# Kernel-feature contexts of two node tiles to two halves of the partitions, and key sums by additions

## What was changed

The 65th column of `HV` goes, and `proj` loses its zero half. Each context product of an even tile goes to partitions 0 to 63 of the PSUM bank, that of an odd tile to 64 to 127; the two halves are added by a matmul with a stacked pair of identities (`twin`) in place of the transpose. The keys are added over the tiles in pairs by four VectorE additions of 125x512 per head, and four matmuls by a column of ones finish the sum. ScalarE scales the keys of tiles 7 to 9 in place of VectorE. The tiles `KS` and `twin` lie in a part of `FT` that is free by then.

```
-                pool.memset(k.HV[:, :, :, DH0:DH0 + 1], 1.0).then_inc(ones, 1)
...
-                dve.memset(k.proj[:], 0.0).then_inc(copied, 1)
...
-                for j in range(2):
-                    half = slice(DH0 * j, DH0 * (j + 1))
-                    dve.tensor_copy(k.proj[half, j, :], k.PS[half, 7, 0:M0]).then_inc(copied, 1)
+                dve.tensor_copy(k.proj[:], k.PS[:, 7, 0:M0])
...
+        room = k.FT[:, 0, :]
+        KS = room[0:PT, 0:4 * M0].rearrange("p (b i m) -> p b i m", b=2, i=2)
+        twin = room[:, 4 * M0:4 * M0 + DH0]
...
-        CTX = k.PS[0:DH0 + 1, 6, 0:M0]
+        CTX = k.PS[:, 6, 0:M0]
...
                 def context(h):
                     for t in range(NT):
-                        if t in (0, 4, 7):
-                            pe.wait_ge(s["kp"], G5 * h + {0: 3, 4: 4, 7: 5}[t])
-                        mm = pe.matmul(CTX, k.HV[:, t, h, :], KP[:, t, :], start=(t == 0), stop=(t == NT - 1))
+                        if t in (0, 4):
+                            pe.wait_ge(s["kp"], 4 * h + {0: 3, 4: 4}[t])
+                        if t == 7:
+                            pe.wait_ge(s["late"], h + 1)
+                        half = slice(DH0 * (t % 2), DH0 * (t % 2 + 1))
+                        mm = pe.matmul(CTX[half, :], k.HV[:, t, h, :], KP[:, t, :], start=(t < 2), stop=(t >= NT - 2))
                     mm.then_inc(s["ctx"], 1)
 
                 def turn_context(h):
                     pe.wait_ge(s["ct"], h + 1)
+                    pe.wait_ge(s["ks"], h + 1)
+                    pe.wait_ge(s["twin"], 2)
                     for m in range(2):
-                        mm = pe.transpose(CTXT[:, m, :], CT1[:, m * 128:(m + 1) * 128], k.ident[0:DH0 + 1, 0:DH0 + 1])
+                        pe.matmul(CTXT[:, m, 0:DH0], CT1[:, m * 128:(m + 1) * 128], twin, start=True, stop=True)
+                    for m in range(2):
+                        for i in range(2):
+                            mm = pe.matmul(CTXT[:, m, DH0:DH0 + 1], KS[:, h % 2, i, m * 128:(m + 1) * 128], k.ones[0:PT, 0:1],
+                                           start=(i == 0), stop=(i == 1))
                     mm.then_inc(s["ctT"], 1)
...
+                def late_keys(h):
...
+                    for t in range(7, NT):
+                        ins = act.activation(KP[:, t, :], QE[:, place(h), t, :], ACT.Identity, bias=eps[0:PT, :], scale=SK[:, t:t + 1])
+                    ins.then_inc(s["late"], 1)
...
-                    for t in range(*((0, 4), (4, 7), (7, 10))[part]):
+                    for t in range(*((0, 4), (4, 7))[part]):
                         ins = dve.tensor_scalar(KP[:, t, :], QE[:, place(h), t, :], SK[:, t:t + 1], EPS0, ALU.mult, ALU.add)
                     ins.then_inc(s["kp"], 3 if part == 0 else 1)
+                    dve.wait_ge(s["kp"], 4 * h + 3 + part)
+
+                def key_sums(h, part):
+
+                    for t in range(*((2, 4), (4, 10))[part], 2):
...
+                        ins = dve.tensor_tensor(KS[:, h % 2], KP[:, 0:2, :] if t == 2 else KS[:, h % 2], KP[:, t:t + 2, :], ALU.add)
+                        ins.then_inc(s["sums" if t < NT - 2 else "ks"], 1)
...
-                            if g >= 2:
+                            if g in (2, 3):
                                 keys(h, g - 2)
+                            if g == 3:
+                                key_sums(h, 0)
+                        key_sums(h, 1)
                         if h >= 1:
                             finish(h - 1)
```

More of the change, by code:

```diff
@@ L604, in opening @@
     kept = k.features_kept = [k.lasting_sem(f"features_kept{i}") for i in range(2)]
-    folds, affine, gained, rows, plain, squared, summed, ones = (
-        k.sem(f"heads_{s}") for s in ("folds", "affine", "gained", "rows", "plain", "squared", "summed", "ones"))
-    loaded, proj_turned, copied = (k.sem(f"proj_{s}") for s in ("loaded", "turned", "copied"))
+    folds, affine, gained, rows, plain, squared, summed = (
+        k.sem(f"heads_{s}") for s in ("folds", "affine", "gained", "rows", "plain", "squared", "summed"))
+    loaded, proj_turned = (k.sem(f"proj_{s}") for s in ("loaded", "turned"))
     k.edges_placed = k.lasting_sem("edges_placed")
@@ L784, in _ @@
                 dve.wait_ge(proj_turned, 1)
-                dve.wait_ge(copied, 1)
-                for j in range(2):
-                    half = slice(DH0 * j, DH0 * (j + 1))
-                    dve.tensor_copy(k.proj[half, j, :], k.PS[half, 7, 0:M0]).then_inc(copied, 1)
+                dve.tensor_copy(k.proj[:], k.PS[:, 7, 0:M0])
                 for t in range(NT - 7, NT):
@@ L890, in favor @@
     names = ("u", "max", "bias", "peak", "peakT", "top", "spread", "shift", "decay", "q", "kp", "turned", "qt", "ctx", "ct",
-             "ctT", "cx", "ot", "otT", "num", "rden", "tmp", "added", "eps")
+             "ctT", "cx", "ot", "otT", "num", "rden", "tmp", "added", "eps", "ks", "sums", "late", "twin")
     s = {n: k.sem(f"fav_{n}") for n in names}
@@ L897, in favor @@
         QE, KP, QT = sb("fav_QE", [PT, 4, NT, M0]), sb("fav_KP", [PT, NT, M0]), sb("fav_QT", [128, 2, 2, N])
-        CT1, OT, CX, eps = sb("fav_CT", [DH0 + 1, M0]), sb("fav_OT", [DH0 + 1, N]), sb("fav_CX", [128, 2, DH0 + 1]), sb("fav_eps", [128, 1])
+        room = k.FT[:, 0, :]
+        KS = room[0:PT, 0:4 * M0].rearrange("p (b i m) -> p b i m", b=2, i=2)
+        twin = room[:, 4 * M0:4 * M0 + DH0]
+        CT1, OT, CX, eps = sb("fav_CT", [128, M0]), sb("fav_OT", [DH0 + 1, N]), sb("fav_CX", [128, 2, DH0 + 1]), sb("fav_eps", [128, 1])
         RM, NB, SK = sb("fav_RM", [PT, 4, NT]), sb("fav_NB", [PT, 4, NT]), sb("fav_SK", [PT, NT])
@@ L934, in score @@
                             mm = pe.matmul(U(score_bank(p, g, i))[:, t % 2, :], k.FT[half, p, t * PT:(t + 1) * PT],
-                                           k.proj[half, i, :], start=True, stop=True)
+                                           k.proj[half, :], start=True, stop=True)
                     mm.then_inc(s["u"], 1)
@@ L1036, in decay @@
                     if h >= 1:
-                        act.wait_ge(s["kp"], G5 * h)
+                        act.wait_ge(s["kp"], 4 * h)
                     act.activation(SK[:], RM[:, place(h), :], ACT.Exp, scale=SC, bias=NK[:, h % 2:h % 2 + 1])\
                         .then_inc(s["decay"], 1)
+                def late_keys(h):
+                    act.wait_ge(s["decay"], h + 1)
+                    if h >= 1:
+                        act.wait_ge(s["ctx"], h)
+                        act.wait_ge(s["ks"], h)
+                    for t in range(7, NT):
+                        ins = act.activation(KP[:, t, :], QE[:, place(h), t, :], ACT.Identity, bias=eps[0:PT, :], scale=SK[:, t:t + 1])
+                    ins.then_inc(s["late"], 1)
                 def store_context(h):
@@ L1073, in _ @@
                                 keep_output(h - 1)
+                            if g == 2:
+                                late_keys(h)
                         store_context(h)
@@ L1106, in keys @@
                             dve.wait_ge(s["ctx"], h)
-                    for t in range(*((0, 4), (4, 7), (7, 10))[part]):
+                    for t in range(*((0, 4), (4, 7))[part]):
                         ins = dve.tensor_scalar(KP[:, t, :], QE[:, place(h), t, :], SK[:, t:t + 1], EPS0, ALU.mult, ALU.add)
                     ins.then_inc(s["kp"], 3 if part == 0 else 1)
+                    dve.wait_ge(s["kp"], 4 * h + 3 + part)
+                def key_sums(h, part):
+                    for t in range(*((2, 4), (4, 10))[part], 2):
+                        if t == 2 and h >= 2:
+                            dve.wait_ge(s["ctT"], h - 1)
+                        if t > 2:
+                            dve.wait_ge(s["sums"], 3 * h + t // 2 - 1)
+                        if t == 6:
+                            dve.wait_ge(s["late"], h + 1)
+                        ins = dve.tensor_tensor(KS[:, h % 2], KP[:, 0:2, :] if t == 2 else KS[:, h % 2], KP[:, t:t + 2, :], ALU.add)
+                        ins.then_inc(s["sums" if t < NT - 2 else "ks"], 1)
                 def finish(h):
@@ L1128, in _ @@
                     dve.wait_ge(s["q"], 2 * G5 * (p + 1))
+                    if p == 0:
+                        for i in range(2):
+                            half = slice(DH0 * i, DH0 * (i + 1))
+                            dve.tensor_copy(twin[half, :], k.ident[half, half]).then_inc(s["twin"], 1)
                     for i in range(2):
@@ L2658, in program @@
                 with ExitStack() as c2:
-                    k.HV = c2.enter_context(nc.sbuf_tensor("HV", [PT, NT, HEADS0, DH0 + 1], F32))
-                    k.proj = c2.enter_context(nc.sbuf_tensor("proj", [128, 2, M0], F32))
+                    k.HV = c2.enter_context(nc.sbuf_tensor("HV", [PT, NT, HEADS0, DH0], F32))
+                    k.proj = c2.enter_context(nc.sbuf_tensor("proj", [128, M0], F32))
```

## The program it belongs to

```
def _softmax_features(x, proj, is_query):
    xn = x * d ** (-0.25)
    u = jnp.einsum('bhnd,md->bhnm', xn, proj)
    diag = 0.5 * jnp.sum(jnp.square(xn), axis=-1, keepdims=True)
    stab = max of u over m (queries), over n and m (keys)
    return ratio * (jnp.exp(u - diag - stab) + EPS)

qkv = layernorm(x).reshape(B, N, H, Dh).transpose(0, 2, 1, 3)
q_p = _softmax_features(qkv, proj, is_query=True)
k_p = _softmax_features(qkv, proj, is_query=False)
k_sum = jnp.sum(k_p, axis=-2)
d_inv = 1.0 / jnp.einsum('bhnm,bhm->bhn', q_p, k_sum)
ctx = jnp.einsum('bhnm,bhnd->bhmd', k_p, qkv)
attn = jnp.einsum('bhnm,bhmd,bhn->bhnd', q_p, ctx, d_inv)
x = x + attn
```

## Where the time went without the edit

| what | value |
|---|---|
| time, median of 3 runs | 1809.42 us |
| the profiled execution: time, span | 1812.39 us, 1810.6 us |
| PE busy in the whole span | 1598.2 us, 88% |
| DVE, ACT, POOL busy | 946.3 us, 664.1 us, 360.6 us |
| matmuls of the context, L962, first and last start | 135.9 us, 313.5 us |
| issues of the scatter, L273 | 160, mean 1218 ns |

### Profiler output for the unedited kernel

One profiled execution on the slowest core, in us unless ns is written; L12 is line 12 of the kernel. 1 busy time (PEld: TensorE's weight loads), 2 busy tenths in 40 slices (PEclk: granted clock), 3 DMA queues, 4 the chain that ended last, 5 costly groups with the idle time before them and its releaser, 6 DMA issues. The chain is left out here.

```text
span 1810.6 us, 18893 instructions
## 1 busy us (share of the span) xinstructions
PE 1598.2 (88%) x6298; PEld 973.5 (54%) x6299; DVE 946.3 (52%) x1881; ACT 664.1 (37%) x1253; POOL 360.6 (20%) x308
## 2 busy tenths in 40 slices
PE   6979999599899999399999499998888799986798
PEld 4545555356565555266665266655344366744464
DVE  7854554899983222311111467655677645566132
ACT  3455554654331111021111233424788743321121
POOL 0477777000000000144443000000000000000354
PEclk9979999799999999599999799999999999998899
DMA  6110000200303331834442831012010100055564
GB/s 180 35 36 2 2 2 2 73 1 1 85 1 102 106 102 56 259 111 128 127 131 85 235 76 50 19 54 58 28 36 8 60 8 28 29 176 189 138 173 124
DMA packets 91316, 140.98 MB, mean 78 GB/s; under 512 B 49480, under 2 KB 61756, under 8 KB 90988
## 3 DMA queue, kind: packets, MB, share of 16 engines
q1 hardware_dynamic: 53190, 92.31, 17.3%
q0 software_dynamic: 34912, 47.66, 10.1%
q10 hardware_dynamic: 3136, 0.01, 0.2%
HBM read 109.35 MB, written 34.10 MB: 79 GB/s over the span
## 5 line engine op out<-in xcount | busy, mean ns | idle before, releaser
L1590 POOL DMA_INDIRECT moe_ring<-normal_rows,LT x40 | 48.5, 1213 | 1136.5 <-DVE LT L1533 1088.6
L273 POOL DMA_INDIRECT edge_list<-KEY,EPOS x160 | 194.8, 1218 | 118.3 <-DVE EPOS L1443 59.9
L1652 PE MATMUL PS<-moe_W,moe_ring 128*125 x480 | 166.5, 498 | 3.0 <-ACT moe_ring L1714 3.0
L1674 PE MATMUL PS<-moe_W,moe_ring 128*125 x480 | 161.6, 486 | 2.1 <-ACT moe_ring L1724 2.1
L342 PE MATMUL PS<-dst_hot,src_hot 125*125 125x500 bf16 (+1 forms) x630 | 124.1, 355 | 21.0 <-DVE dst_hot L470 21.0
L827 PE MATMUL PS<-XN_layer,gcn_block 125*125 125x384 f32 x400 | 135.1, 495 | 0.0
L2291 PE MATMUL PS<-attention_P,hx 125*65 125x500 f32 (+1 forms) x240 | 101.0, 565 | 31.0 <-DVE attention_P L2179 30.9
L1772 DVE TENSOR_TENSOR moe_ring<-PS,moe_ring 125x768 f32<-125x768 f32 x40 | 38.3, 958 | 160.3 <-PE PS L1674 160.3
L1652 PEld LDWEIGHTS PS<-moe_W,moe_ring 128*125 128x125 f32 x480 | 89.0, 192 | 60.7 <-issue 8.6
L1674 PEld LDWEIGHTS PS<-moe_W,moe_ring 128*125 128x125 f32 x480 | 87.0, 188 | 57.1 <-issue 2.6
L342 PEld LDWEIGHTS PS<-dst_hot,src_hot 125*125 125x125 bf16 x630 | 84.0, 143 | 61.8 <-DVE dst_hot L470 24.5
(11 more groups left out here) (350 smaller groups left out, 2793.8 us busy)
## 6 DMA issues: line engine op xcount, KB each, us to landing
moe_W<-in_L_ffn_w_fc SPq DMA_DIRECT2D x8, 1152.0 KB, 7.6
moe_W<-in_L_ffn_w_proj SPq DMA_DIRECT2D x8, 1152.0 KB, 13.9
moe_W<-in_L_ffn_W SPq DMA_DIRECT2D x8, 1152.0 KB, 9.8
normal_rows<-moe_rt_Z SPq DMA_DIRECT2D x20, 336.0 KB
front_YG<-y_rows SPq DMA_DIRECT2D x10, 672.0 KB
attention_arms<-arms_rows SPq DMA_DIRECT2D x10, 546.9 KB
mixer_W<-in_L_mix_w_qkv SPq DMA_DIRECT2D x2, 2304.0 KB, 9.9
X<-in_x SPq DMA_DIRECT2D x5, 672.0 KB
```

The source lines that it names most:

```text
L273: pool.indirect_dma_start(out=k.edge_list, out_offset=bass.IndirectOffsetOnAxis(ap=k.EPOS[:, c:c + 1], axis=0), in_=k.KEY[:, c:c + 1], in_ ...
L1652: mm = pe.matmul(k.PS[0:PT, 2 + j % 2, 0:F0], XT[:, c, :], W1[:, bass.ds(e, 1), c, :].rearrange("p o n -> p (o n)"), start=(c == 0), stop= ...
L1674: mm = pe.matmul(k.PS[0:PT, 5 + h, 0:HALF], GT[:, c, :], W2[:, bass.ds(e, 1), c, h * HALF:(h + 1) * HALF].rearrange("p o n -> p (o n)"), s ...
```

## Forecast, written ahead of the run

TensorE was taken to bound the heads, and the scatter's words the stage's end, so only about 4 us of the heads' gain counted: 1809.4 - 4 = 1805.4 us, range 1801 to 1811 us.

## Measured

The edit cost 1.5% of the run time.

The changed kernel takes 1834.56 us, the median of 4 runs (1829.84 to 1845.95), against 1808.45 us before (4 runs): 26.1 us more by the medians, and a ratio of 1.0149 with a 95% interval of 1.0111 to 1.0188. Its profiled execution took 1831.69 us with a span of 1829.7 us.

What follows compares the result with a forecast made beforehand.

Steps and rivals of the forecast that it cites:

- Ten context products in two halves of the columns: Context products per head: overlapping column halves cut 4.48 us to about 2.8 us or less, about 1.7 us saved.
- The sums and the folding of the halves: TensorE's added work after each head's context products: gives back perhaps 0.5 us of the saving.
- TensorE is the busiest engine: Heads' stage: TensorE busy 28.49 of 30 us; 12 to 18 us less over 12 heads, ending near 310 us.
- The stage cannot end before the scatter's words are there: Stage end: words asked for at 318.33 us, load 2.58 us, first use about 321 us, not 325.09; about 4 us gained.
- The additions may hold up GpSimd: GpSimd's scatter issues: one in four additions adding 0.55 us ends it 7 us later, kernel about 1812 us; slower chance 0.12.

## Looking back

### Why the prediction was wrong

The forecast was 1805.4 us, 4 us faster, within 1801 to 1811 us; measured were 1834.56 us against 1808.45 us. The main cause is the order of VectorE's queue. The new key additions stand ahead of the reduction that TensorE needs before it can begin the next pair. TensorE, done earlier with its context, waits there five times, 13.6 us in all, and behind each wait it runs at 1.2 GHz for 3.4 to 10.2 us. With nothing changed but the reduction put ahead of the last three additions the kernel took 1815.16 us, 19.4 us less.

Step by step:

- *Ten context products in two halves of the columns take about 2.8 us or less in place of 4.48 us.* Right, and better: 2.38 us.
- *The sums and the folding of the halves give back perhaps 0.5 us per head.* Too small: from the first folding product to the end of the one-column products are 1.5 us at full clock (325.56 to 327.05), in place of 0.34 us for the two transposes. Eight one-column records take 1.00 us, 0.13 us each, not much less than the 0.17 us of a record with 64 columns (0.66 us for four). The Trainium skill, "TensorEngine Tiling (Array Packing)", section "Instruction Overhead", says that a product with one column has the same latency as one with 60. The trace comes near that, with 0.13 us against 0.17 us. Of 2.1 us saved about 0.9 us is left.
- *TensorE is the busiest engine, so its saving brings the heads' end to about 310 us.* This is the step that failed. Busy shares were compared, and the order in which VectorE's queue serves TensorE was not followed. At the end of a pair of the kernel before, VectorE was ready 1.4 us before TensorE needed the maxima (reduction over at 253.88 us, scores at 255.24 us, in the fence below). With a context shorter by 2.1 us and VectorE's chain longer by nearly 2 us (2.83 us of additions for three scalings) the reserve became a wait of 2.5 us. The heads ended at 348.77 us, later than the 324.45 us before.
- *TensorE's clock* was not in the sum at all. In the kernel before it was granted 0.98 of full speed over the heads, in the changed kernel 0.88. With the five waits filled by products that nobody reads, and the wait for VectorE otherwise as it was, the kernel took 1819.34 us, 15.2 us less: work that follows a wait took 6.92 us in place of 10.06 us. The heads ended 13.1 us earlier by that (335.71 us), and 26.2 us earlier with the reduction ahead (322.58 us), which takes the 13.6 us of waits away too. So about half of what the heads lost is the waits, and the other half the low clock behind them.
- *The stage cannot end before the scatter's words are there, which leaves about 4 us of the heads' gain.* The wait is right, and the reason that no repair of the heads alone wins anything; its size was wrong. The sum added the 2.58 us of the load's row to the time at which the words are asked for, and got 321 us for their first use. With the reduction ahead, 5.5 us passed from the asking to the first use (324.32 to 329.84 us), and 5.3 us with one key addition per head as well (320.55 to 325.87 us). By that the first use in the kernel before could not come before 318.33 + 5.3 = 323.6 us, an estimate, against 325.09 us: 1.5 us were to be had, not 4. With the reduction ahead and one key addition per head in place of four, the heads ended at 312.07 us, 12.4 us earlier than before; the first operation on the words started at 325.87 us against 325.09 us, and the kernel took 1809.30 us, a ratio of 0.9999.
- *The additions may hold up GpSimd and end the scatter some 7 us later.* The prediction named this as the strongest way to a slower kernel. It exists, but it is not what made this one slower: in the changed kernel the last issue ended 3.8 us later (320.62 against 316.87 us), hidden behind heads that ended later still. With the reduction ahead it does set the end: the last issue ends at 322.86 us, and the first operation on the words starts 4.75 us later than before. Of the 20 issues there that took over 1.24 us in place of 1.19 us, 19 overlap a VectorE addition of two tiles in SBUF, and took 1.38 to 1.87 us. The Trainium skill, "SBUF — State Buffer", section "SBUF: two separate sides", says that a VectorE operation with two SBUF inputs and a GpSimd operation that reads SBUF exclude each other, since they share a pair of ports. The trace agrees in part: another 27 issues overlap such an addition and took 1.24 us at most. With one key addition per head in place of four the 134 issues took 162.2 us in place of 166.7 us.

The reserve in the kernel before:

```profile
253.48 0.40 DVE L1096 TENSOR_REDUCE fav_g<-PS 1x2 f32<-1x250 f32 x1
...
254.11 1.13 PE L934 MATMUL PS<-proj,FT_layer 64*125 64x256 f32 x8
```

With the reduction ahead four stretches at the lower clock remain, some 14 us (mean clock 0.96). Each stands behind a wait of 0.7 to 1.5 us for the last key addition, without which the context cannot be folded. With one key addition per head these waits are gone, and the clock is 1.00 from 139 us to the end of the heads, with the same narrow products. So the products alone do not make the low stretches. Not shown: why two of the six waits were followed by no fall of the clock. The scaling of three tiles by ScalarE was not tried by itself.

### What to carry to other kernels

Before a saving on the busiest engine is counted, follow the next result that this engine waits for through the queue that makes it: what the change puts ahead of it there, against the reserve in the trace. An idle gap on TensorE may cost more than its length, because what follows can run at half clock; such a gap is worth closing by order, or even by filling. And see what else must end before the stage does, here a scatter of 134 issues, before anything is hoped of a shorter stage; take its time up to the first use of what it brings, and not from the row of the load alone.

### What was not expected of the hardware

- Column halves of the array work side by side in fp32 as the row halves do, on which eight records of the scores take 1.13 us: ten products of 125x64 by 125x256 took 2.38 us where ten with 65 columns took 4.48 us.
- With each of four idle gaps of 2.49 us and one of 3.65 us the granted clock went from 1.00 to 0.50, from 0.6 us before the gap's end to 2.4 us behind it, and stayed there for 3.4 to 10.2 us of mostly busy work. With the reduction ahead it also fell behind four of six gaps of 0.7 to 1.5 us, for 3.4 us each.
- ScalarE's scaling of 125x256 from SBUF to SBUF with scale and bias from tiles took 0.615 us (median of 36), where VectorE needs 0.346 us.
